# Bias and norm rows spread by TensorE, all weights in one transfer: a two-layer graph kernel on eight cores

## The chip, the cores and the metric

The kernel runs on all 8 cores of one Trainium2 chip. Each core computes 512 of the 4096 output rows and exchanges nothing with the others. The metric is the device time of one execution, in microseconds, set by the slowest core; the profile shows that core.

## The reference

Two graph layers, each with a layer norm and a relu in front and a residual around it. `adj` is 4096 by 4096, `x` is 4096 by 128, all float32.

```python
h = relu(layernorm(x))
x = x + (1 / (sum(adj, 1) + beta))[:, None] * (adj @ h + beta[:, None] * h) @ kernel + bias      # layer 0
h = relu(layernorm(x))
m = h @ W_msg + b_msg
p = sigmoid((m @ W_q) @ (m @ W_k).T / sqrt(128) + gate_bias)
agg = (p * adj * adj) @ m
u = relu(concatenate([h, agg], 1) @ W_upd + b_upd)
x = x + layernorm(u) * ln_gamma + ln_beta                                                        # layer 1
```

## The kernel before

Every core computes layer 0 for all 4096 nodes (it needs the messages of all of them) and layer 1 for its own 512. Nodes are cut in 8 blocks of 512, the core's own first. For each block `b` the core reads the 8 MB of transposed `adj` that belong to it: 32 chunks of 128 source nodes, taken in pairs as 16 units of 512 KB, or in quads of 1 MB for the first three blocks (`load_quad`). Units land in a ring of 10 places, `adj`, and SP issues the load of a unit only when its place is free, that is, when TensorE (or the engine that makes the low part) and VectorE's degree sum have used the unit ten places earlier (`place_free`). SP's order of DMAs is written out by hand: one quad after another, and behind some quads other loads, which are the parts of `x` (`X_AFTER_QUAD`), the weights and the rows.

A unit is multiplied in one of two ways. A native unit goes straight into float32 matmuls of 512 columns (line 446), each of which the profile shows as two records. The others are split: ScalarE copies the unit to a rounded high part (`adj_hi`, line 669), GpSimd or VectorE subtracts it for the low part (`adj_lo`, line 1057, and line 879), and TensorE makes three passes (lines 429, 430 and 433). All units of block 0 and the first four of block 1 are native; the fifth unit of block 1, in that block's third quad, is the first split one. VectorE adds every unit into `deg_ps` (line 865).

The start: TensorE makes 16 warm-up matmuls, ScalarE issues the load of `cols_sb` and later makes the first layer norm's output in 8 groups of four chunks (`h_group`, line 655, each group with a high part behind it, line 661). TensorE adds the diagonal (line 464) and follows the groups. When a block is complete, its sums are copied (`copy_sums`, line 688), multiplied with the first weight `W0` (`project`, lines 478 and 480), scaled and added to `x1` by VectorE (`residual`), normalised with GpSimd's help (`normaliser`), and turned into messages, while TensorE works on the next blocks. From block 2 on the gated sums of layer 1 run in between. GpSimd adds the first bias to `x1` once per block (`add_bias`, line 1050).

Six 128 by 128 weights lie in `w_sb` and 513 row values (first bias, update bias, gamma, beta, gate bias) in `rows_sb`, where every partition holds all of them. Before, they come in four transfers on SP's queue: behind the eighth quad (`FIRST_WEIGHT_AFTER_QUAD`) the first bias, broadcast to 128 partitions, and `W0`; behind the tenth (`WEIGHTS_AFTER_QUAD`) the other five weights; behind the eighteenth (`ROWS_AFTER_QUAD`) the other 385 row values, broadcast.

```python
sp.dma_start(BIAS0, rows[0:F].partition_broadcast(P)).then_inc(bias_landed, 16)
sp.dma_start(W0, weights[:, 0, :]).then_inc(w0_landed, 16)
```

Of the kernel before, what the change touches and what calls it, by code (L numbers as in the profile page):

```python
# [20 lines left out]
P = 128  # L21
N = 4096
F = 128
# [24 lines left out]
GROUP_SIZE = [QUAD] * GROUPS  # L48

X_AFTER_QUAD = {0: (1, 2), 1: (3,), 2: (4,), 3: (5,), 4: (6,), 5: (7,)}  # L50
FIRST_WEIGHT_AFTER_QUAD = 7
WEIGHTS_AFTER_QUAD = 9
ROWS_AFTER_QUAD = 17


GATED_FROM = 2
# [7 lines left out]
ACT = mybir.ActivationFunctionType  # L64
# [54 lines left out]
def gnn_kernel(nc, x, adj_t, weights, rows, cols, out):  # L119
    ctx = ExitStack()  # L120
    with ctx:
        def sb(name, shape, dt=F32):
            return ctx.enter_context(nc.sbuf_tensor(name, shape, dt))
# [4 lines left out]
        def sem(name):  # L128
            return ctx.enter_context(nc.semaphore(name))
# [29 lines left out]
        ident = sb("ident", [P, P])  # L159
        diagonal = sb("diagonal", [P, QUAD, P])  # L160
        ones = sb("ones", [P, 1])
        unused = sb("unused", [P, 1])
        minus_half = sb("minus_half", [P, max(GROUP_SIZE)])
        stats_sb = sb("stats_sb", [P, QUAD, 6])
# [20 lines left out]


        x_landed = [sem(f"x_landed{g}") for g in range(GROUPS)]
        w0_landed = sem("w0_landed")
        bias_landed = sem("bias_landed")
        w_landed = sem("w_landed")  # L190
        rows_landed = sem("rows_landed")
        cols_landed = sem("cols_landed")
        adj_landed = [sem(f"adj_landed{r}") for r in range(RING)]
        gate_adj_landed = [sem(f"gate_adj_landed{pr}") for pr in range(2)]
# [170 lines left out]
        @block.sync  # L365
        def _(sp):
            def place_free(b, k):

                before = place_of(b, k) - RING
                if before < 0:  # L370
                    return
                b, k = (before + PAIR) // UNITS, (before + PAIR) % UNITS
                if native(b, k):
                    sp.wait_ge(native_used, NATIVES.index((b, k)) + 1)
                else:
                    wait_lo(sp, (b, k))
                sp.wait_ge(deg_added, b * DEG_OPS + max(k, 1))

            def load_quad(b, q, source):
                first = place_of(b, PAIR * q) % RING  # L380
                place_free(b, PAIR * q)
                place_free(b, PAIR * q + 1)
                sp.dma_start(adj[:, first:first + 2, :, :].rearrange("p r a w -> p (r a) w"), source).then_inc(
                    adj_landed[first], 16)

            def load_unit(b, k, source):
                here = place_of(b, k) % RING
                place_free(b, k)
                sp.dma_start(adj[:, here, :, :], source).then_inc(adj_landed[here], 16)

            def load_x(g):
                sp.dma_start(group_cols(x1, g), group_cols(x, g)).then_inc(x_landed[g], 16)  # L392

            load_x(0)
            for pr in range(2):
                sp.dma_start(gate_pair(0, pr), adj_t[0, 0][:, pr * PAIR:(pr + 1) * PAIR, :]).then_inc(
                    gate_adj_landed[pr], 16)
            for d in range(BLOCKS * QUADS):
                b, q = d // QUADS, d % QUADS
                if whole(b):  # L400
                    if d:
                        load_quad(b, q, adj_t[b, q])
                else:
                    for pr in range(2):
                        load_unit(b, 2 * q + pr, adj_t[b, q][:, pr * PAIR:(pr + 1) * PAIR, :])
                for g in X_AFTER_QUAD.get(d, ()):
                    load_x(g)
                if d == FIRST_WEIGHT_AFTER_QUAD:
                    sp.dma_start(BIAS0, rows[0:F].partition_broadcast(P)).then_inc(bias_landed, 16)
                    sp.dma_start(W0, weights[:, 0, :]).then_inc(w0_landed, 16)  # L410
                if d == WEIGHTS_AFTER_QUAD:
                    sp.dma_start(w_sb[:, 1:6, :], weights[:, 1:6, :]).then_inc(w_landed, 16)
                if d == ROWS_AFTER_QUAD:
                    sp.dma_start(rows_sb[:, F:4 * F + 1], rows[F:4 * F + 1].partition_broadcast(P)).then_inc(
                        rows_landed, 16)
            for x_tail in range(IN_STREAM, BLOCKS):
                load_quad(BLOCKS, x_tail - IN_STREAM, adj_t[0, x_tail])
            for half in range(2):
                sp.wait_ge(out_ready, half + 1)
                sp.dma_start(half_cols(out, half), half_nodes(node_a, 0, half).rearrange("p a f -> p (a f)")).then_inc(  # L420
                    out_stored, 16)
            sp.wait_ge(out_stored, 32)
# [3 lines left out]
        def _(pe):  # L426
# [41 lines left out]
            def project(e):  # L468

                spare = agg_ps[:, e % 2, :]  # L470
                pe.wait_ge(sums_copied, e + 1)
                pe.wait_ge(deg_done, e + 1)
                if e == 0:
                    pe.wait_ge(w0_landed, 16)
                else:
                    pe.wait_ge(msgt_split, e)
                for a in range(QUAD):
                    pe.matmul(spare[:, a:a + 1], sub(deg_sb, a), ones[:, 0:1], start=True, stop=True)
                for a in range(QUAD):
                    mm = pe.matmul(sub(scr, a), sub(agg_sb, a), W0, start=True, stop=True)  # L480
                mm.then_inc(projected, 1)
# [107 lines left out]
                    query()  # L589


            pe.wait_ge(consts_ready, 2)
            pe.wait_ge(ident_ready, 1)
            for _ in range(WARM_UP):
                pe.matmul(scr[:, 0:P], ident[:, :], ident[:, :], start=True, stop=True)
            for b in range(BLOCKS):
                for k in range(UNITS):
                    if k == 0:
                        add_diagonal(b)
                    neighbour_sums(b, k)  # L600
                    if b == 1 and k == PE_G:
                        pe.wait_ge(w_landed, 16)
                        pe.matmul(logit_ps[:, 0, 0:F], WQ_T, WK_T, start=True, stop=True).then_inc(g_ready, 1)
                    for e, place in epilogues(b, k):
                        epilogue(e, place)
                    for pair in gate_stage(b, k, PE_LOGITS):
                        logits(*pair)
                    for pair in gate_stage(b, k, AGGREGATE):
                        aggregate(*pair)
# [30 lines left out]
        @block.scalar  # L640
        def _(act):
            act.dma_start(cols_sb[:, :], cols).then_inc(cols_landed, 16)

            def load_gate_adj(x, pr):
                act.wait_ge(pair_used, 2 * (x - 1) + pr + 1)
# [13 lines left out]
            def h_part_hi(g):  # L659
                act.wait_ge(h_ready, g + 1)  # L660
                act.activation(group_cols(h_hi, g), group_cols(msg, g), ACT.Copy).then_inc(h_hi_ready, 1)
# [74 lines left out]
            def sigmoid(x, pr):  # L736
                m = 2 * x + pr
                if m == 0:
                    act.wait_ge(rows_landed, 16)
                act.wait_ge(logit_ready, m + 1)  # L740
                act.activation(logits_of(m)[:, :, :], logits_of(m)[:, :, :], ACT.Sigmoid, bias=GATE_BIAS,  # L741
                               scale=float(F) ** -0.5).then_inc(sig_ready, 1)
# [21 lines left out]
            for g in range(GROUPS):  # L764
                h_group(g)
                if g:
                    h_part_hi(g - 1)
            h_part_hi(GROUPS - 1)
            for b in range(BLOCKS):
                for k in range(UNITS):  # L770
# [62 lines left out]
        def _(dve):  # L833
            dve.memset(ones[:, :], 1.0).then_inc(consts_ready, 1)
            dve.memset(minus_half[:, :], -0.5).then_inc(consts_ready, 1)

            def layer_stats(parts, n, ln):

# [72 lines left out]
            def own_terms():  # L911

                dve.wait_ge(own_copied, 1)
                dve.wait_ge(rows_landed, 16)
                dve.tensor_tensor(u1[:, :, :], u1[:, :, :], B_UPD.unsqueeze(1).broadcast_to([P, QUAD, F]),
                                  ALU.add).then_inc(u1_ready, 1)
                dve.wait_ge(h2_ready, 1)
                dve.tensor_tensor(nodes(x1, 0), nodes(x1, 0), BETA_LN.unsqueeze(1).broadcast_to([P, QUAD, F]),
                                  ALU.add).then_inc(beta_added, 1)
# [101 lines left out]
        def _(pool):  # L1021
# [1 line left out]
            pool.wait_ge(ident_zeroed, 1)  # L1023
            pool.affine_select(out=ident[:, :], in_=ident[:, :], compare_op=ALU.not_equal, fill=1.0, base=0,
                               pattern=[[-1, P]], channel_multiplier=1).then_inc(ident_ready, 1)
            pool.wait_ge(consts_ready, 2)
            def inv_std(n, ln, shifted):
                rows_n = ln[2].shape[1]
                pool.wait_ge(stats_ready, n + 1)
# [33 lines left out]
                    h_part_lo(g - 3)  # L1063
            for g in range(GROUPS - 3, GROUPS):
                h_part_lo(g)
            pool.wait_ge(bias_landed, 16)
            for b in range(BLOCKS):
                for k in range(UNITS):
                    if (b, k) in LO_POOL:
# [51 lines left out]
```

## Time and profile before

| | us |
|---|---|
| median of 3 runs (316.68 to 318.36) | 317.16 |
| the profiled execution | 314.4 |
| its span on the slowest core, core 1 | 312.2 |
| its spans on the eight cores | 307.1 to 312.2 |
| TensorE busy on core 1 | 292.3 (94%) |
| VectorE, GpSimd, ScalarE busy | 255.2, 235.0, 185.8 |
| moved by DMA | 77.72 MB, 249 GB/s over the span |

The span runs from the first to the last instruction of a core. The page divides it into 40 slices of 7.8 us; times within it count from the span's start. A wait is put down to the semaphore that came last. "Landing" is the time from the issue of a DMA to its completion. The granted clock is a share of 2.4 GHz.

### The profile page before, as it was taken

How to read it: one execution, taken by the hardware profiler on the slowest of the kernel's cores; microseconds unless marked ns; L12 is line 12 of the kernel's file. 1: busy time of each engine (PE TensorE's matmuls, PEld its weight loads, DVE VectorE, ACT ScalarE, POOL GpSimd, SP SyncE). 2: the span in 40 equal slices, each digit the busy share in tenths (PEclk: the TensorE clock that was granted, in tenths of full speed). 3: DMA queues.
4: the chain of work that ended last, by engine and by line, in shares of the span. 5: the costliest groups of instructions: out<-in, count | busy, mean ns of one | idle time of the engine just before them, and what ended most of it. 6: DMA issues, size and time to landing. Idle time of an engine off the chain costs nothing.

```text
span 312.2 us, 3854 instructions; the slowest of 8 cores (307.1 to 312.2 us)
## 1 busy us (share of the span) xinstructions
PE 292.3 (94%) x1179; PEld 201.5 (65%) x1179; DVE 255.2 (82%) x373; ACT 185.8 (60%) x277; POOL 235.0 (75%) x163
## 2 busy tenths in 40 slices
PE   7689979869999999999999999999999999999991
PEld 7334345537686757886687658866887668766541
DVE  1487955899899995999989995999999978994734
ACT  4275611571787554897369735976498746954631
POOL 3375850698688498997999999999999999950302
PEclk9979999968999999999999999999999999999997
DMA  6999999964998869999799977999899999940000
GB/s 157 372 258 395 205 323 350 316 242 142 275 275 306 295 218 270 185 335 288 240 282 304 286 301 131 332 325 369 252 175 347 299 287 262 322 202 0 0 0 34
DMA packets 19027, 77.72 MB, mean 249 GB/s; under 512 B 2240, under 2 KB 2880, under 8 KB 15808
## 3 DMA queue, kind: packets, MB, share of 16 engines
q1 hardware_dynamic: 17424, 72.23, 73.9%
q10 hardware_dynamic: 1584, 5.26, 7.1%
q8 instruction: 9, 0.15, 0.2%
q14 instruction: 10, 0.08, 0.1%
HBM read 77.22 MB, written 0.26 MB: 248 GB/s over the span
## 4 chain that ended last, share of the span: by engine, by line
PE 46%; DMA 20%; POOL 18%; DVE 7%; SPq 3%; issue 2%; ACT 2%; POOLq 0%; DVEq 0%; ACTq 0%
DMA adj<-in_adj_t 15%; POOL tile_lo L1057 13%; PE agg_ps L446 8%; PE agg_ps L433 7%; PE gate_agg_ps L537 7%; PE agg_ps L429 6%; PE agg_ps L430 6%; DMA x<-in_x 5%; DVE deg_ps L865 3%; POOL x L1050 1%; POOL ve_sb L1034 1%; SPq L392 1%; PE scr L492 1%; ACT tile_hi L669 1%; PE scr L480 1%
## 5 line engine op out<-in xcount | busy, mean ns | idle before, releaser
L1057 POOL TENSOR_TENSOR tile_lo<-adj,tile_hi 128x1024 fp32r<-128x1024 f32 x69 | 176.0, 2578 | 25.1 <-ACT tile_hi L669 24.8
L865 DVE TENSOR_TENSOR deg_ps<-deg_ps,adj 128x1024 f32<-128x1024 f32 x112 | 137.4, 1227 | 10.6 <-DMA adj<-in_adj_t 4.0
L669 ACT ACTIVATE tile_hi<-adj 128x1024 fp32r<-128x1024 f32 x89 | 92.4, 1054 | 45.3 <-DMA adj<-in_adj_t 25.0
L446 PE MATMUL agg_ps<-adj,msg 128*128 128x512 f32 x148 | 70.7, 619 | 5.7 <-ACT msg L655 3.3
L433 PE MATMUL agg_ps<-tile_lo,h_hi 128*128 128x512 f32 x178 | 70.9, 398 | 4.9 <-POOL tile_lo L1057 4.9
L429 PE MATMUL agg_ps<-tile_hi,h_hi 128*128 128x512 f32 x178 | 74.9, 421 | 0.0
L430 PE MATMUL agg_ps<-tile_hi,h_lo 128*128 128x512 f32 x178 | 69.7, 391 | 0.0
L446 PEld LDWEIGHTS agg_ps<-adj,msg 128*128 128x128 f32 x148 | 28.4, 198 | 37.8 <-issue 33.3
L433 PEld LDWEIGHTS agg_ps<-tile_lo,h_hi 128*128 128x128 f32 x178 | 33.6, 189 | 14.7 <-POOL tile_lo L1057 7.8
L429 PEld LDWEIGHTS agg_ps<-tile_hi,h_hi 128*128 128x128 f32 x178 | 33.7, 189 | 8.4 <-issue 2.6
L430 PEld LDWEIGHTS agg_ps<-tile_hi,h_lo 128*128 128x128 f32 x178 | 33.7, 189 | 8.4 <-issue 2.2
L879 DVE TENSOR_TENSOR tile_lo<-adj,tile_hi 128x1024 fp32r<-128x1024 f32 x20 | 36.0, 1802 | 2.1 <-ACT tile_hi L669 2.0
L1030 POOL TENSOR_SCALAR ve_sb<-mean_var_sb 128x4 f32<-128x4 f32 (+1 forms) x11 | 4.7, 427 | 29.5 <-DVE mean_var_sb L844 29.1
L655 ACT ACTIVATE msg<-x,agg_sb 128x128 f32<-128x128 f32 x32 | 13.2, 482 | 16.3 <-POOL agg_sb L1040 16.3
L537 PE MATMUL gate_agg_ps<-gate_adj,msg 128*128 128x512 f32 x48 | 22.6, 592 | 0.0
L741 ACT ACTIVATE logit_ps<-logit_ps,rows_sb 128x1024 f32<-128x1024 f32 x14 | 15.1, 1077 | 7.0 <-PE logit_ps L433 7.0
L862 DVE TENSOR_TENSOR deg_ps<-adj 128x1024 f32<-128x1024 f32 x7 | 14.6, 2085 | 3.6 <-DMA adj<-in_adj_t 2.8
L840 DVE BATCH_NORM_STATS2 agg_sb<-x 128x6 f32<-128x128 f32 x32 | 6.9, 279 | 12.2 <-DMA x<-in_x 12.2
L537 PEld LDWEIGHTS gate_agg_ps<-gate_adj,msg 128*128 128x128 f32 x48 | 9.1, 190 | 11.5 <-issue 11.5
L688 ACT ACTIVATE agg_sb<-agg_ps 128x512 f32<-128x512 f32 x7 | 4.2, 597 | 20.4 <-PE agg_ps L446 20.4
L1050 POOL TENSOR_TENSOR x<-x,rows_sb 128x512 f32<-128x512 f32 x8 | 14.2, 1777 | 1.5 <-DMA rows_sb<-in_rows 1.5
L931 DVE TENSOR_TENSOR gate_adj<-gate_adj,logit_ps 128x1024 f32<-128x1024 f32 x12 | 14.5, 1210 | 0.0
(116 smaller groups left out, 341.3 us busy)
## 6 DMA issues: line engine op xcount, KB each, us to landing
adj<-in_adj_t SPq DMA_DIRECT2D x80, 512.0 KB, 12.0
adj<-in_adj_t SPq DMA_DIRECT2D x25, 1024.0 KB, 12.7
gate_adj<-in_adj_t ACTq DMA_DIRECT2D x10, 512.0 KB, 10.9
x<-in_x SPq DMA_DIRECT2D x8, 256.0 KB, 11.4
gate_adj<-in_adj_t SPq DMA_DIRECT2D x2, 512.0 KB, 7.6
w_sb<-in_weights SPq DMA_DIRECT2D x1, 320.0 KB, 16.9
out<-node_a SPq DMA_DIRECT2D x2, 128.0 KB, 1.7
rows_sb<-in_rows SPq DMA_DIRECT2D x1, 192.5 KB, 8.9
```

The lines of the kernel that those rows point to most:

```text
L429: pe.matmul(dst, w_hi, m_hi, start=start, stop=False)
L430: pe.matmul(dst, w_lo, m_hi, start=False, stop=False)
L433: return pe.matmul(dst, w_hi, m_lo, start=False, stop=stop)
L446: mm = pe.matmul(dst, msg[:, c, :], adj_unit(b, k)[:, i, :], start=start, stop=stop)
L537: mm = pe.matmul(gate_agg_ps[:, :], msg[:, c, :], gate_pair(x, pr)[:, i, :], start=c == 0, stop=c == CHUNKS - 1)
L669: act.activation(tile_hi[:, tile_slot(unit), :, :], adj_unit(b, k), ACT.Copy).then_inc(hi_ready, 1)
L741: act.activation(logits_of(m)[:, :, :], logits_of(m)[:, :, :], ACT.Sigmoid, bias=GATE_BIAS, scale=float(F) ** -0.5).then_inc(sig_ready, 1)
L862: dve.tensor_tensor(deg_ps[:, :, :], adj_unit(b, 0), here, ALU.add).then_inc(deg_added, 1)
L865: dve.tensor_tensor(deg_ps[:, :, :], deg_ps[:, :, :], here, ALU.add).then_inc(deg_added, 1)
L879: dve.tensor_tensor(tile_lo[:, s, :, :], adj_unit(b, k), tile_hi[:, s, :, :].bitcast(F32), ALU.subtract).then_inc(lo_vector_ready, 1)
L1050: pool.tensor_tensor(here, here, BIAS0.unsqueeze(1).broadcast_to([P, GROUP_SIZE[g], F]), ALU.add).then_inc(bias_added, 1)
L1057: pool.tensor_tensor(tile_lo[:, s, :, :], adj_unit(b, k), tile_hi[:, s, :, :].bitcast(F32), ALU.subtract).then_inc(lo_pool_ready, 1)
```

## The change

The 513 row values come in one transfer of 2052 bytes into partition 0, issued by ScalarE at the start. Between the warm-up and the first diagonal TensorE waits for it and multiplies a column of ones with it, in two matmuls: 512 columns into `scr` and one column into `logit_ps`. ScalarE copies both back to `rows_sb` on all partitions after the second group of the first layer norm. Whoever needs a row waits for `rows_ready`. All six weights come in one transfer of 384 KB behind the eighth quad, and the first projection waits for that. The three other transfers on SP's queue are gone.

```diff
-FIRST_WEIGHT_AFTER_QUAD = 7
-WEIGHTS_AFTER_QUAD = 9
-ROWS_AFTER_QUAD = 17
+WEIGHTS_AFTER_QUAD = 7
...
+        ones_row = sb("ones_row", [1, P])
...
-                if d == FIRST_WEIGHT_AFTER_QUAD:
-                    sp.dma_start(BIAS0, rows[0:F].partition_broadcast(P)).then_inc(bias_landed, 16)
-                    sp.dma_start(W0, weights[:, 0, :]).then_inc(w0_landed, 16)
                 if d == WEIGHTS_AFTER_QUAD:
-                    sp.dma_start(w_sb[:, 1:6, :], weights[:, 1:6, :]).then_inc(w_landed, 16)
-                if d == ROWS_AFTER_QUAD:
-                    sp.dma_start(rows_sb[:, F:4 * F + 1], rows[F:4 * F + 1].partition_broadcast(P)).then_inc(
-                        rows_landed, 16)
+                    sp.dma_start(w_sb[:, :, :], weights).then_inc(w_landed, 16)
...
                 if e == 0:
-                    pe.wait_ge(w0_landed, 16)
+                    pe.wait_ge(w_landed, 16)
...
-            pe.wait_ge(consts_ready, 2)
+            pe.wait_ge(consts_ready, 3)
             pe.wait_ge(ident_ready, 1)
             for _ in range(WARM_UP):
                 pe.matmul(scr[:, 0:P], ident[:, :], ident[:, :], start=True, stop=True)
+            pe.wait_ge(rows_landed, 16)
+            pe.matmul(scr[:, :], ones_row[:, :], rows_sb[0:1, 0:4 * F], start=True, stop=True)
+            pe.matmul(logit_ps[:, 0, 0:1], ones_row[:, :], rows_sb[0:1, 4 * F:4 * F + 1], start=True,
+                      stop=True).then_inc(rows_spread, 1)
...
             act.dma_start(cols_sb[:, :], cols).then_inc(cols_landed, 16)
+            act.dma_start(rows_sb[0:1, :], rows.rearrange("(a r) -> a r", a=1)).then_inc(rows_landed, 16)
...
                 if m == 0:
-                    act.wait_ge(rows_landed, 16)
+                    act.wait_ge(rows_ready, 2)
...
                 if g:
                     h_part_hi(g - 1)
+                if g == 1:
+                    act.wait_ge(rows_spread, 1)
+                    act.activation(rows_sb[:, 0:4 * F], scr[:, :], ACT.Copy).then_inc(rows_ready, 1)
+                    act.activation(rows_sb[:, 4 * F:4 * F + 1], logit_ps[:, 0, 0:1], ACT.Copy).then_inc(rows_ready, 1)
...
             dve.memset(minus_half[:, :], -0.5).then_inc(consts_ready, 1)
+            dve.memset(ones_row[:, :], 1.0).then_inc(consts_ready, 1)
...
-                dve.wait_ge(rows_landed, 16)
+                dve.wait_ge(rows_ready, 2)
...
-            pool.wait_ge(bias_landed, 16)
+            pool.wait_ge(rows_ready, 2)
```

## Rows read from the trace of the kernel before

**Rows 1.** The cores' spans and mean granted clock.
```profile
core 1: 312.2 us, clock 0.977
...
core 4: 310.9 us, clock 0.988
```

**Rows 2.** A window of core 1: length, engines' busy us, clock, DMA share, GB/s.
```profile
66.00:99.50 33.50, 33.19 (x136) 23.96 (x137) 31.24 (x37) 19.65 (x28) 27.94 (x16) 0.91 0.77 247
```

**Rows 3.** The chain that ended last, in order of time: start, us, what.
```profile
8.32 17.09 DMA x<-in_x
...
36.74 16.75 DMA adj<-in_adj_t
53.52 2.01 ACT tile_hi L669 x2
```

**Rows 4.** Windows of 8 us of core 1, columns as in rows 2.
```profile
26.00:34.00 8.00, 8.00 (x20) 3.56 (x19) 7.69 (x27) 3.86 (x10) 5.77 (x10) 1.00 1.04 389
34.00:42.00 8.00, 7.37 (x18) 3.00 (x17) 7.16 (x7) 4.34 (x11) 6.57 (x8) 1.00 0.91 181
42.00:50.00 8.00, 6.25 (x24) 3.38 (x22) 3.79 (x4) 0.60 (x1) 2.49 (x2) 1.00 1.00 354
```

**Rows 5.** The DMA packets from 34 to 42 us; the size counts are cumulative.
```profile
DMA packets 471, 1.45 MB, mean 181 GB/s; under 512 B 58, under 2 KB 310, under 8 KB 310
```

**Rows 6.** DMA issues of the whole span: KB each, us to landing.
```profile
rows_sb<-in_rows SPq DMA_DIRECT2D x1, 192.5 KB, 8.9
rows_sb<-in_rows SPq DMA_DIRECT2D x1, 64.0 KB, 16.4
...
cols_sb<-in_cols ACTq DMA_DIRECT2D x1, 16.5 KB, 3.1
```

**Rows 7.** Timeline of SP's DMA issues: start, us, instruction.
```profile
25.95 0.50 SPq L409 DMA_DIRECT2D rows_sb<-in_rows  x1
...
33.29 3.29 SPq L412 DMA_DIRECT2D w_sb<-in_weights  x1
```

**Rows 8.** A window of 4 us of core 1, columns as in rows 2.
```profile
77.00:81.00 4.00, 3.96 (x23) 2.97 (x22) 3.83 (x5) 2.51 (x4) 0.23 (x1) 1.00 0.88 148
```

**Rows 9.** TensorE's timeline to 58 us; brackets: idle before, and who ended it.
```profile
8.75 1.13 PE L464 MATMUL agg_ps<-diagonal,msg 128*128 128x128 f32 x8 [0.57 <-ACT msg L655]
...
16.63 19.10 PE L446 MATMUL agg_ps<-adj,msg 128*128 128x512 f32 x40 [3.32 <-ACT msg L655]
...
36.36 7.13 PE L446 MATMUL agg_ps<-adj,msg 128*128 128x512 f32 x16 [0.63 <-DMA adj<-in_adj_t]
...
46.13 3.70 PE L446 MATMUL agg_ps<-adj,msg 128*128 128x512 f32 x8 [1.75 <-DMA adj<-in_adj_t]
...
49.67 0.95 PE L478 MATMUL agg_ps<-ones,deg_sb 128*128 128x1 f32 x8
...
57.07 0.50 PE L433 MATMUL agg_ps<-tile_lo,h_hi 128*128 128x512 f32 x1 [1.55 <-POOL tile_lo L1057]
```

**Rows 10.** ScalarE's timeline, columns as in rows 9.
```profile
3.81 0.20 ACT L761 ACTIVATE unused<-cols_sb 128x1 f32<-128x1 f32 x1 [1.36 <-DMA cols_sb<-in_cols]
...
16.91 1.63 ACT L655 ACTIVATE msg<-x,agg_sb 128x128 f32<-128x128 f32 x4
...
23.23 1.65 ACT L655 ACTIVATE msg<-x,agg_sb 128x128 f32<-128x128 f32 x4 [2.10 <-POOL agg_sb L1040]
...
43.53 0.60 ACT L688 ACTIVATE agg_sb<-agg_ps 128x512 f32<-128x512 f32 x1 [3.71 <-PE agg_ps L446]
```

**Rows 11.** TensorE's waits and windows behind them, first core 1, then core 4.
```profile
66.27 0.80 PE L433 MATMUL agg_ps<-tile_lo,h_hi 128*128 128x512 f32 x1 [2.85 <-POOL tile_lo L1057]
71.00:72.00 1.00, 1.00 (x4) 0.45 (x3) 1.00 (x1) 0.00 (x0) 1.00 (x2) 0.50 0.00 0
...
65.71 0.50 PE L433 MATMUL agg_ps<-tile_lo,h_hi 128*128 128x512 f32 x1 [2.83 <-POOL tile_lo L1057]
66.00:67.00 1.00, 1.00 (x5) 0.76 (x5) 1.00 (x2) 1.00 (x4) 1.00 (x1) 1.00 0.95 221
```

More of the change, by code:

```diff
@@ L187, in gnn_kernel @@
         x_landed = [sem(f"x_landed{g}") for g in range(GROUPS)]
-        w0_landed = sem("w0_landed")
-        bias_landed = sem("bias_landed")
         w_landed = sem("w_landed")
         rows_landed = sem("rows_landed")
+        rows_spread = sem("rows_spread")
+        rows_ready = sem("rows_ready")
         cols_landed = sem("cols_landed")
@@ L1025, in _ @@
                                pattern=[[-1, P]], channel_multiplier=1).then_inc(ident_ready, 1)
-            pool.wait_ge(consts_ready, 2)
+            pool.wait_ge(consts_ready, 3)
             def inv_std(n, ln, shifted):
```

## Prediction

> **What bounds the kernel now.** I began with the spans. Core 1 ends last, at 312.2 us in an execution of 314.4 us, so 2.2 us lie around the span; core 4 comes next at 310.9 us [rows 1]. Seconds, not shares, then: windows as long as one block of the steady work takes. In the first of them, from 66 us, TensorE is busy 33.19 of 33.5 us [rows 2], and in none of the six behind it less. So from there to the end the kernel is a fixed amount of TensorE work, and nothing that only makes DMA, VectorE or GpSimd easier shows there. A gain must come from before 66 us or from the short tail, which the change leaves alone.
>
> So I read the chain of waits backwards from 66.27 us, where TensorE's solid run begins. TensorE waited there for a low part made by GpSimd [rows 11], which goes back through a layer norm and VectorE to ScalarE's first high part at 53.52 us, which had waited for a piece of adj that was issued at 36.74 us and took 16.75 us [rows 3]. The fixed work between that landing (53.5 us) and TensorE's solid run (66.27 us) is 12.8 us. The reader should see that this piece, the third quad of block 1, is the hinge of the start: if it lands earlier by some time, everything behind it starts earlier by that time, as long as TensorE itself arrives in time.
>
> Why did it need 16.75 us? It was the stream that was slow. In the 8 us from 26 us the core's DMA engines moved 389 GB/s and from 42 us 354 GB/s, but from 34 to 42 us only 181 GB/s, although the engines were busy 0.91 of that time [rows 4]. In this stretch 252 packets (310 less 58) were between 512 and 2048 bytes [rows 5]. The only transfers with such rows in flight then are the broadcast of the first bias and the first weight, 64 KB each in 128 rows of 512 bytes: 256 packets. The broadcast was issued at 25.95 us, with the weight right behind it, and landed 16.4 us later, at the end of the slow stretch [rows 6, 7]. A second broadcast (192.5 KB in rows of 1540 bytes, behind the 18th quad) leaves the same mark: from 77 to 81 us the rate is 148 GB/s [rows 6, 8].
>
> **The change, part by part.** *The two 512-byte transfers leave the stream.* The slow stretch moved 1.45 MB [rows 5]. At the rate behind it (354 GB/s) that needs 4.1 us instead of 8, so 3.9 us are lost; at the rate ahead of it (389 GB/s) 3.7 us, so 4.3 us lost [rows 4]. Since the engines idled for 0.09 of the stretch, 0.7 us may have another reason: at least 3.2 us. The bias's own 64 KB go as well (0.2 us at 354 GB/s). The first weight's 64 KB now ride in rows of 3072 bytes. The nearest row for these is the transfer of the other five weights, 320 KB in rows of 2560 bytes, which lies in the stretch from 42 us that ran at 354 GB/s [rows 4, 6], so I charge no more than their bytes. The stream reaches the hinge quad earlier by 3.4 to 4.5 us; I take 3.5, near the lower end, because a transfer has landed only when the slowest of the engines is done.
>
> The Trainium skill ("DMA: Bandwidth & Descriptors", Specifications) puts the smallest transfer at line rate at 512 bytes. By that rule the 128 KB would cost 0.4 us and the change would gain 0.2 us. The trace disagrees: 181 GB/s while such packets go through.
>
> *All weights move ahead of the ninth and tenth quads.* That is 256 KB more ahead of these two, 0.7 us at 354 GB/s, and nothing ahead of the hinge quad, which stood behind all weights already. The ninth quad still comes 2.8 us earlier (3.5 less 0.7). TensorE stood still 1.75 us for it at 46.13 us [rows 9], and that wait goes. SP issues fewer DMAs: the weights' issue at 33.29 us held SP for 3.29 us, and the hinge quad was issued right behind it [rows 7, 3]. An earlier issue is hidden by the full stream. The projection now waits for all weights, but it starts only at 49.67 us [rows 9], and weights that are issued at 26 us land ahead of the ninth quad, which lands at 46 us already now.
>
> *Does TensorE arrive in time?* Its first two high-part passes end at 55.52 us (57.07 less the wait of 1.55). Without the wait of 1.75 us and the one of 0.63 us at 36.36 us they end at 53.1 us [rows 9]. The first low part moves from 57.07 to 53.6 us, so TensorE will still wait about 0.5 us for it. The hinge decides, with little to spare: if the low part came earlier than 53.1 us, TensorE itself would be late. That caps what reaches the end at 4.0 us.
>
> *TensorE's two new matmuls.* The nearest rows are four 512-column matmuls in 3.70 us and four one-column matmuls in 0.95 us [rows 9]: 0.92 and 0.24 us, together 1.2 us. They fall between the warm-up and the first diagonal, where TensorE waited 0.57 us for ScalarE, so the first diagonal starts 0.6 us later; behind it TensorE waits 3.32 us for the next group [rows 9]. Cost nothing, and 0.6 us if that wait were gone.
>
> *ScalarE* issues one more DMA (0.5 us, as SP's issue of the broadcast [rows 7]), ahead of a wait of 1.36 us that lasts until the column table lands [rows 10]. Behind the second group it makes two copies: 0.60 us as for the 512-wide copy of the sums, and 0.20 us as for its smallest activation [rows 10]. The third group comes 0.8 us later, and the wait of 2.10 us ahead of the fifth swallows the delay [rows 10]. TensorE starts on the second group at 16.63 us and needs four matmuls (3.7 us) for it [rows 9]; ScalarE ends the third group at 18.5 us plus 0.8. Cost nothing; 0.8 us if TensorE did wait. VectorE's third memset is off every path.
>
> *GpSimd* no longer waits for the first bias; what it does next waits for high parts that hang on the hinge. Gain nothing.
>
> *The second broadcast disappears:* about 2.3 us of stream time (4 us at 148 GB/s would be 1.7 us at 354 [rows 4, 8]). TensorE in that window is busy 33.19 of 33.5 us [rows 2]. Gain nothing, at most the 0.3 us that is left.
>
> **Sum:** -3.5 us for the hinge, all else hidden. Core 1: 312.2 - 3.5 = 308.7 us, execution 310.9 us. The median of the runs shown is 317.16 us, 2.8 us above the profiled one; I carry the difference over: 317.16 - 3.5 = 313.7 us, 313.2 to 313.8 with the bounds (4.0 and 3.4 us). A measurement here tells about 0.5% (1.6 us) from no change.
>
> **The rivals.** *The clock takes part of it back.* Behind its 2.85 us wait that ends at 66.27 us core 1 ran at a granted clock of 0.50, the 1.2 GHz level, until past 71 us, a loss of about 3.0 us (half of 66 to 72 us). Core 4 had the same kind of wait, 2.83 us, and kept 1.00, the 2.4 GHz level [rows 11]. This wait stays, since its length hangs on the hinge and not on the stream. If the clock now falls on core 4 too, that core ends at 310.9 - 3.5 + 3.0 = 310.4 us, and the run takes 1.7 us more than forecast: 315.4 us. For it: core 1. Against it: core 4.
>
> *The clock gives more.* If on core 1 the clock does not fall, core 4 is last at 307.4 us, and the time is 312.4 us, or 311.9 with the upper bound of the gain; a little less if the waits at 36 and 46 us cost other cores their clock too.
>
> *The small rows are innocent.* If the slow stretch came from something else at that time, the change gives back only bytes, 0.2 us, and stays within 0.5%: 317.0 us. By the 512-byte rule of the Trainium skill ("DMA: Bandwidth & Descriptors", Specifications) it would go this way. Against it: the second broadcast slows its own stretch in the same way [rows 8].
>
> *The row lands late, and the kernel gets slower.* The row of 2052 bytes now gates TensorE's first real matmul. The nearest transfer, issued by ScalarE at the same place, took 3.1 us [rows 6]; the slowest in the chain, an x transfer of the start on SP's queue, took 17.09 us [rows 3]. With two matmuls of 1.2 us behind it, a row that lands at 10.9 us uses up the waits of 0.57 and 3.32 us, and the 0.5 us at the hinge make it 11.4 us. A landing at 18.3 us (17.09 us behind an issue at 1.2, which is 3.81 less 3.1 plus 0.5 [rows 10, 6, 7]) costs 6.9 us: 320.6 us. Against it: it goes through ScalarE's queue, ahead of everything heavy.
>
> **How the numbers follow.** Forecast (3.4 to 4.0 us reach the end, clocks as now) 0.52; clock takes part back 0.20, half of it below 315.6; clock gives more 0.10; small rows innocent 0.10; row late 0.08. Faster by over 0.5%: 0.52 + 0.10 + 0.10 = 0.72. Same: 0.10 + 0.10 = 0.20. Slower: 0.08. The range goes from 311.4 (clock gives more, upper bound, other cores too) to 316.8 us, which leaves out the last two cases. The likeliest case alone is 313.2 to 313.8 us.
>
> **What would show it.** The stretch from 34 to 42 us above 330 GB/s with no packets of 512 bytes; ScalarE's first high part at about 50 us instead of 53.52; TensorE's wait at 46 us gone; its solid run from about 62.8 us. The two new matmuls end before 10 us, and the third group's activations start near 17.7 us. I am wrong if the slow stretch stays, if the first diagonal starts after 12 us, or if the high part comes early and the solid run does not.

## The result, and the profile after

The changed kernel takes 313.37 us (median of 11 runs) beside 316.86 us for the kernel before (11 runs): a ratio of 0.9895, 95% interval 0.9868 to 0.9922. The forecast was 313.7 us. The number was met, but one term behind it was charged to the wrong work, and it was too large; the runs below show that. Ratios are taken from the fast runs alone, while a median in the table below is over all runs, so the two do not always divide (e3).

The two profiled executions must not be subtracted: before it took 314.4 us, less than any of the eleven runs, and after it was the slowest of eleven (315.7 us). So stages are compared, over all eight cores. These are the spans after, a core per row:

```profile
core 0: 313.5 us, clock 0.985
core 1: 310.6 us, clock 0.991
...
core 4: 306.9 us, clock 0.983
```

Core 0 is last now. Its windows of the start and two of the middle (columns as in [rows 2]), and in the next fence its packets from 34 to 42 us:

```profile
26.00:34.00 8.00, 6.70 (x16) 2.77 (x16) 6.71 (x19) 3.94 (x10) 5.36 (x11) 1.00 0.97 273
34.00:42.00 8.00, 8.00 (x20) 3.38 (x20) 7.17 (x14) 5.54 (x15) 6.75 (x9) 1.00 1.02 331
42.00:50.00 8.00, 7.33 (x29) 4.03 (x27) 5.08 (x5) 0.60 (x1) 2.98 (x3) 1.00 0.99 332
...
198.00:231.50 33.50, 32.49 (x141) 23.13 (x140) 29.98 (x36) 21.69 (x31) 31.02 (x14) 1.00 0.99 279
231.50:265.00 33.50, 32.65 (x142) 23.65 (x141) 28.57 (x36) 22.30 (x27) 32.98 (x18) 1.00 0.95 285
```

```profile
DMA packets 452, 2.65 MB, mean 331 GB/s; under 512 B 50, under 2 KB 50, under 8 KB 178
```

The slow stretch is gone. Core 0 moves 331 GB/s from 34 to 42 us, where it had 220, and no core has a packet between 512 and 2048 bytes there; core 1 had 252 [rows 5]. Core 1 itself, the core of [rows 4], moves 301 GB/s instead of 181:

```profile
34.00:42.00 8.00, 6.44 (x16) 2.40 (x14) 5.78 (x12) 5.02 (x13) 7.05 (x10) 1.00 1.00 301
```

Over all cores the mean rate of this stretch rose from 215 to 318 GB/s. Then core 0's timelines, of ScalarE and of TensorE:

```profile
4.13 0.20 ACT L759 ACTIVATE unused<-cols_sb 128x1 f32<-128x1 f32 x1 [1.12 <-DMA cols_sb<-in_cols]
...
17.05 0.57 ACT L768 ACTIVATE rows_sb<-scr 128x512 f32<-128x512 f32 x1
17.52 0.15 ACT L769 ACTIVATE rows_sb<-logit_ps 128x1 f32<-128x1 f32 x1
17.57 1.64 ACT L653 ACTIVATE msg<-x,agg_sb 128x128 f32<-128x128 f32 x4
...
52.01 2.00 ACT L667 ACTIVATE tile_hi<-adj 128x1024 fp32r<-128x1024 f32 x2 [7.08 <-DMA adj<-in_adj_t]
```

```profile
7.97 1.12 PE L590 MATMUL scr<-rows_sb,ones_row 1*128 1x512 f32 x2
8.93 0.27 PE L591 MATMUL logit_ps<-rows_sb,ones_row 1*128 1x1 f32 x2
9.13 1.16 PE L457 MATMUL agg_ps<-diagonal,msg 128*128 128x128 f32 x8
...
16.77 15.67 PE L439 MATMUL agg_ps<-adj,msg 128*128 128x512 f32 x32 [3.04 <-ACT msg L653]
33.73 10.57 PE L439 MATMUL agg_ps<-adj,msg 128*128 128x512 f32 x24 [1.30 <-DMA adj<-in_adj_t]
...
45.86 3.70 PE L439 MATMUL agg_ps<-adj,msg 128*128 128x512 f32 x8 [0.67 <-DMA adj<-in_adj_t]
...
55.58 0.51 PE L426 MATMUL agg_ps<-tile_lo,h_hi 128*128 128x512 f32 x1 [0.33 <-POOL tile_lo L1060]
...
64.77 0.50 PE L426 MATMUL agg_ps<-tile_lo,h_hi 128*128 128x512 f32 x1 [2.83 <-POOL tile_lo L1060]
```

The two matmuls (7.97 and 8.93 us) follow the warm-up without a wait, so the row is there in time. The hinge (ScalarE's first high part) is at 52.01 us on core 0, which had it at 53.55 us before. The wait of 2.83 us ahead of the solid run is still there.

The table sets the stages of all kernels side by side: "hinge" is the mean over the eight cores of the start of that first high part, "rate" the mean of the cores from 34 to 42 us. Both come from one profiled execution of each kernel. The runs e1 to e4, e5 to e8 and e9 to e12 each shared a chip and their runs of the kernel before (medians 316.48, 314.51 and 314.89 us).

| kernel | bias broadcast | hinge us | rate GB/s | median us | ratio to before (95%) |
|---|---|---|---|---|---|
| before, first profile | yes | 52.80 | 215 | 316.86 | 1 |
| after, first profile | no | 51.13 | 318 | 313.37 | 0.9895 (0.9868 to 0.9922) |
| e1 before again | yes | 54.56 | 204 | 316.14 (one run) | |
| e2 after again | no | 51.21 | 326 | 313.12 | 0.9913 (0.9882 to 0.9944) |
| e3 rows part alone | no | 51.88 | 321 | 314.03 | 0.9902 (0.9867 to 0.9938) |
| e4 weights part alone | yes | 53.45 | 242 | 316.44 | 0.9995 (0.9967 to 1.0023) |
| e5 after, broadcast added | yes | 53.28 | 218 | 314.63 | 1.0002 (0.9971 to 1.0032) |
| e6 after, 512-byte rows added | no | 50.25 | 318 | 312.59 | 0.9925 (0.9899 to 0.9951) |
| e7 after, second broadcast kept | no | 49.49 | 326 | 312.26 | 0.9923 (0.9896 to 0.9949) |
| e8 after, filled wait | no | 50.38 | 324 | 310.77 | 0.9877 (0.9841 to 0.9913) |
| e9 rows part, five weights late | no | 48.42 | 332 | 311.30 | 0.9885 (0.9867 to 0.9903) |
| e10 as e9, filled wait | no | 48.32 | 332 | 310.11 | 0.9840 (0.9817 to 0.9862) |
| e11 as e10, first wait filled too | no | 48.95 | 327 | 310.90 | 0.9875 (0.9858 to 0.9892) |
| e12 as e8, again | no | 50.19 | 325 | 311.94 | 0.9899 (0.9869 to 0.9929) |

### The profile page after: what moved, and what is told of

It reads as the page before. It is cut to its first block, busy times and chain, and to the rows that moved or that the text cites. A ratio compares the mean times of both kernels' runs of the same rounds, so it can differ in the third digit from the quotient of the medians.

```text
span 313.5 us, 3863 instructions; the slowest of 8 cores (305.7 to 313.5 us)
## 1 busy us (share of the span) xinstructions
PE 293.5 (94%) x1183; PEld 200.7 (64%) x1183; DVE 255.1 (81%) x374; ACT 187.2 (60%) x279; POOL 233.7 (75%) x163
## 4 chain that ended last, share of the span: by engine, by line
PE 43%; DMA 28%; POOL 16%; DVE 4%; SPq 3%; ACT 2%; issue 2%; POOLq 0%; DVEq 0%; ACTq 0%
DMA adj<-in_adj_t 20%; POOL tile_lo L1060 13%; PE agg_ps L439 8%; DMA x<-in_x 8%; PE agg_ps L426 6%; PE gate_agg_ps L530 6%; PE agg_ps L422 6%; PE agg_ps L423 6%; DVE deg_ps L868 2%; SPq L391 1%; PE scr L485 1%; ACT tile_hi L667 1%; PE logit_ps L422 1%; SPq L382 1%; PE logit_ps L426 1%
## 5 line engine op out<-in xcount | busy, mean ns | idle before, releaser
L439 PE MATMUL agg_ps<-adj,msg 128*128 128x512 f32 x148 | 70.0, 615 | 5.0 <-ACT msg L653 3.0
L426 PEld LDWEIGHTS agg_ps<-tile_lo,h_hi 128*128 128x128 f32 x178 | 33.5, 188 | 16.0 <-POOL tile_lo L1060 9.1
L422 PEld LDWEIGHTS agg_ps<-tile_hi,h_hi 128*128 128x128 f32 x178 | 33.5, 188 | 8.1 <-issue 2.4
L882 DVE TENSOR_TENSOR tile_lo<-adj,tile_hi 128x1024 fp32r<-128x1024 f32 x20 | 35.3, 1766 | 1.6 <-ACT tile_hi L667 1.6
L1033 POOL TENSOR_SCALAR ve_sb<-mean_var_sb 128x4 f32<-128x4 f32 (+1 forms) x11 | 5.4, 492 | 29.0 <-DVE mean_var_sb L847 28.6
L1033 POOL TENSOR_SCALAR agg_sb<-agg_sb 128x4 f32<-128x4 f32 x8 | 1.9, 234 | 16.3 <-DVE agg_sb L847 16.2
```

The source lines that it names most:

```text
L422: pe.matmul(dst, w_hi, m_hi, start=start, stop=False)
L426: return pe.matmul(dst, w_hi, m_lo, start=False, stop=stop)
L439: mm = pe.matmul(dst, msg[:, c, :], adj_unit(b, k)[:, i, :], start=start, stop=stop)
L882: dve.tensor_tensor(tile_lo[:, s, :, :], adj_unit(b, k), tile_hi[:, s, :, :].bitcast(F32), ALU.subtract).then_inc(lo_vector_ready, 1)
```

## The experiments

**Both kernels again (e1, e2).** The kernels are unchanged.

> The kernel before, once more, for a second profile. Both theories: nothing changes. If the slow stretch belongs to the 512-byte rows, the DMA rate falls below 200 GB/s again for about 4 us between 34 and 42 us on every core, and the first split high part starts at 52 to 54.5 us on all cores (mean of the first profile 52.8 us). If that stretch was an accident of one execution, it is not there.

> The changed kernel, once more. Ratio to before 0.989 as in the first comparison. The first profile after had the first split high part at a mean of 51.1 us over the cores, only 1.7 us earlier than before, where the prediction said 3.5. If that execution was a late one (it was the slowest of eleven), this profile has it at 49.5 to 50.5 us; if the stream really gains only 1.7 us, at 51 us again, and the rest of the gain has another place.

Core 1's window, packets and first high part (ScalarE's timeline) in the kernel before, a fence for each view; behind them window and high part of the same core in the changed one:

```profile
34.00:42.00 8.00, 8.00 (x20) 3.59 (x19) 7.44 (x12) 5.10 (x13) 6.84 (x9) 1.00 0.66 183
```

```profile
DMA packets 433, 1.46 MB, mean 183 GB/s; under 512 B 49, under 2 KB 268, under 8 KB 268
```

```profile
53.82 2.00 ACT L669 ACTIVATE tile_hi<-adj 128x1024 fp32r<-128x1024 f32 x2 [7.88 <-DMA adj<-in_adj_t]
```

```profile
34.00:42.00 8.00, 8.00 (x20) 3.58 (x19) 7.50 (x14) 5.82 (x15) 7.24 (x9) 1.00 0.99 322
```

```profile
50.23 2.01 ACT L667 ACTIVATE tile_hi<-adj 128x1024 fp32r<-128x1024 f32 x2 [4.58 <-DMA adj<-in_adj_t]
```

The slow stretch belongs to the kernel before (204 GB/s over the cores again). The hinge moves by 1.7 us between the first two profiles and by 3.4 us between these two. The changed kernel's hinge was the same in both (51.13 and 51.21 us), so it was not a late execution after; the kernel before differs, by 1.8 us from one execution to another.

**One part alone (e3, e4).** Rows spread by matmuls, weights in two transfers as before; and the reverse.

The first, against the changed kernel:

```diff
-WEIGHTS_AFTER_QUAD = 7
+FIRST_WEIGHT_AFTER_QUAD = 7
+WEIGHTS_AFTER_QUAD = 9
...
                 if d == WEIGHTS_AFTER_QUAD:
-                    sp.dma_start(w_sb[:, :, :], weights).then_inc(w_landed, 16)
+                    sp.dma_start(w_sb[:, 1:6, :], weights[:, 1:6, :]).then_inc(w_landed, 16)
...
+                if d == FIRST_WEIGHT_AFTER_QUAD:
+                    sp.dma_start(W0, weights[:, 0, :]).then_inc(w0_landed, 16)
```

The second, against the kernel before:

```diff
-WEIGHTS_AFTER_QUAD = 9
+WEIGHTS_AFTER_QUAD = 7
...
-                    sp.dma_start(W0, weights[:, 0, :]).then_inc(w0_landed, 16)
...
-                    sp.dma_start(w_sb[:, 1:6, :], weights[:, 1:6, :]).then_inc(w_landed, 16)
+                    sp.dma_start(w_sb[:, :, :], weights).then_inc(w_landed, 16)
```

> Only the rows part of the change: the rows come as one row spread by two matmuls, the weights come in two transfers as before (first weight in 512-byte rows behind the eighth quad, the others behind the tenth). If every 512-byte row costs the stream alike, this brings about half: 1.6 to 2.2 us (ratio 0.993 to 0.995). If the broadcast, which reads one address again and again, is the dear one, it brings most of the 3.3 us (ratio 0.990 to 0.991). If small rows are innocent: 0 to 0.2 us.

> Only the weights part: all six weights in one transfer behind the eighth quad, the two broadcasts as before. If every 512-byte row costs alike, 1.3 to 1.8 us (ratio 0.994 to 0.996). If only the broadcast is dear, 0 to 0.4 us (ratio 0.999 to 1.000). If moving 256 KB ahead of the ninth quad costs something, slower by up to 0.7 us.

The rows part alone gives the whole gain, the weights part nothing. First the packets of core 0 from 34 to 42 us with the rows part alone, then window, packets and first high part of core 5 with the weights part alone:

```profile
DMA packets 509, 2.67 MB, mean 334 GB/s; under 512 B 58, under 2 KB 186, under 8 KB 192
```

```profile
34.00:42.00 8.00, 7.72 (x18) 3.06 (x17) 7.00 (x12) 4.61 (x12) 6.57 (x8) 1.00 0.96 169
```

```profile
DMA packets 391, 1.35 MB, mean 169 GB/s; under 512 B 42, under 2 KB 169, under 8 KB 273
```

```profile
54.22 2.00 ACT L667 ACTIVATE tile_hi<-adj 128x1024 fp32r<-128x1024 f32 x2 [9.53 <-DMA adj<-in_adj_t]
```

In the first, 128 packets of 512 bytes (186 less 58), all of the first weight, pass at 334 GB/s. In the second, 127 such packets, all of the broadcast, leave 169 GB/s. Same size, same count, other price.

**The dear transfer added (e5), and its control (e6).** One more transfer of 64 KB in 128 rows of 512 bytes behind the weights, into a buffer that nothing reads.

The added transfer of e5, then that of e6 (the lines for the buffer and for SP's wait at the end are left out):

```diff
+                    sp.dma_start(spare[:, :], rows[0:F].partition_broadcast(P)).then_inc(spare_landed, 16)
```

```diff
+                    sp.dma_start(spare[:, :], weights[:, 0, :]).then_inc(spare_landed, 16)
```

> The changed kernel with one more transfer behind the weights: the first bias, broadcast again in 128 rows of 512 bytes, into a buffer that nothing reads. If the broadcast is what the change removed, the slow stretch and the late first split high part (53 to 54.5 us) are back and the ratio to before is 0.998 to 1.001. If the second broadcast or the engines' waits were the gain, the ratio stays at 0.990 to 0.992.

> The same, but the 128 rows of 512 bytes are those of the first weight, each from its own address. If repeating one address is the cost, this costs only its bytes, 0.2 us: ratio 0.990 to 0.992 and a high part near 51.4 us. If 512-byte rows as such cost, half of the gain goes: 0.995.

Core 7's window, packets and first high part, in three fences with the broadcast (e5), then in three with the control (e6):

```profile
34.00:42.00 8.00, 8.00 (x20) 3.55 (x19) 7.28 (x12) 4.95 (x13) 7.23 (x10) 1.00 0.94 201
```

```profile
DMA packets 443, 1.60 MB, mean 201 GB/s; under 512 B 50, under 2 KB 175, under 8 KB 303
```

```profile
52.87 2.00 ACT L672 ACTIVATE tile_hi<-adj 128x1024 fp32r<-128x1024 f32 x2 [6.97 <-DMA adj<-in_adj_t]
```

```profile
34.00:42.00 8.00, 8.00 (x20) 3.56 (x19) 7.44 (x7) 3.86 (x10) 7.84 (x10) 1.00 0.99 318
```

```profile
DMA packets 575, 2.55 MB, mean 318 GB/s; under 512 B 65, under 2 KB 193, under 8 KB 321
```

```profile
50.38 2.00 ACT L672 ACTIVATE tile_hi<-adj 128x1024 fp32r<-128x1024 f32 x2 [7.47 <-DMA adj<-in_adj_t]
```

One broadcast of 64 KB takes back the whole gain (1.0002 against 0.9925) and puts the hinge 3.0 us later (53.28 against 50.25 us). The same bytes in rows of the same size from 128 addresses cost nothing that the times show: 0.9925 beside 0.9923 for e7, which has no such rows (its hinge is 0.8 us earlier, in one execution of each). With e3 and e4 this puts the cause on the transfer with the repeated source. What about it is dear was not separated: the broadcasts also read another array (`rows`) than the control (`weights`), and all eight cores make theirs, so it is not shown that one core alone would pay.

**The second broadcast kept (e7).** The rows from the update bias on are broadcast once more behind the eighteenth quad, and their users wait for it.

```diff
+                if d == 17:
+                    sp.wait_ge(rows_ready, 2)
+                    sp.dma_start(rows_sb[:, F:4 * F + 1], rows[F:4 * F + 1].partition_broadcast(P)).then_inc(
+                        again_landed, 16)
```

> The changed kernel, but the second broadcast (192.5 KB behind the eighteenth quad) stays, and the sigmoid and the last terms wait for it. The prediction's theory: it lies under TensorE's work, so its absence brings nothing, and the ratio is that of the change, 0.990 to 0.992. Rival: it is part of the gain, 0.993 to 0.997.

Core 1's window of the slow part that this transfer makes:

```profile
72.00:74.00 2.00, 1.95 (x12) 1.36 (x11) 1.97 (x2) 1.42 (x3) 0.00 (x0) 1.00 0.73 54
```

The stream falls to 54 GB/s, TensorE is busy 1.95 of 2.00 us, and the ratio is that of e6 on the same chip. Under TensorE's work the same kind of transfer costs nothing that can be measured here.

**The wait ahead of the solid run filled (e8, e12).** Nine matmuls of the identity, with results that nothing reads.

```diff
                         pe.matmul(logit_ps[:, 0, 0:F], WQ_T, WK_T, start=True, stop=True).then_inc(g_ready, 1)
+                        for _ in range(FILL):
+                            pe.matmul(logit_ps[:, 1, 0:P], ident[:, :], ident[:, :], start=True, stop=True)
```

> The changed kernel with nine matmuls of the identity, results unread, ahead of TensorE's wait at 62 to 65 us (about 2.2 us of work in a wait of up to 2.85 us). If the lower granted clock behind that wait is caused by the wait and costs up to 1.6 us on most cores, the clock stays at 1.00 there and the ratio falls to 0.986 to 0.988. If the clock's fall there does not reach the end, or the filling delays the cores whose wait is short, the ratio stays at 0.990 to 0.993.

> The filling alone, once more, on the same chip as the three others: 0.986 to 0.989 as before; if its lead over the change was chance, 0.990 to 0.993.

Core 0 in e2: TensorE's wait, and windows ahead of its end and behind it. Then core 0 in e8: TensorE's timeline with the filling, and a window behind the wait:

```profile
63.22 0.80 PE L426 MATMUL agg_ps<-tile_lo,h_hi 128*128 128x512 f32 x1 [2.86 <-POOL tile_lo L1060]
```

```profile
63.00:64.00 1.00, 0.78 (x2) 0.68 (x3) 1.00 (x1) 1.00 (x2) 1.00 (x2) 0.50 0.90 303
67.00:68.00 1.00, 1.00 (x3) 0.36 (x2) 0.90 (x2) 0.00 (x0) 1.00 (x1) 0.50 0.08 33
```

```profile
58.67 2.17 PE L603 MATMUL logit_ps<-ident 128*128 128x128 f32 x18
62.12 0.50 PE L427 MATMUL agg_ps<-tile_lo,h_hi 128*128 128x512 f32 x1 [0.81 <-POOL tile_lo L1063]
```

```profile
64.00:65.00 1.00, 1.00 (x5) 0.46 (x4) 1.00 (x1) 0.00 (x0) 1.00 (x2) 1.00 0.88 311
```

Unfilled, the granted clock stood at 0.50 (1.2 GHz) behind this wait on six of eight cores of the first profile after, for a loss of 1.7 us each (half the time at that level), and on three of eight in e9. Filled, it stood at 1.00 (2.4 GHz) from 60 to 72 us on all eight cores in each of four profiles (e8, e10, e11, e12). On the chip of e8 the ratio is 0.9877 beside 0.9925 and 0.9923 for e6 and e7; on that of e9 to e12 it falls from 0.9885 to 0.9840 with the filling. The second run of the filling alone gave 0.9899, above what was expected, with no plain changed kernel on that chip beside it. So 0.4% is likely, and not measured to the tenth.

**The other weights behind the hinge quad (e9, e10), and the first wait filled too (e11).**

The first edit is that of e9 against e3, the second that of e11 against e10; e10 has the first and the filling of e8.

```diff
-WEIGHTS_AFTER_QUAD = 9
+WEIGHTS_AFTER_QUAD = 12
```

```diff
                     neighbour_sums(b, k)
+                    if b == 0 and k == 1:
+                        for _ in range(FILL_FIRST):
+                            pe.matmul(logit_ps[:, 1, 0:P], ident[:, :], ident[:, :], start=True, stop=True)
```

> Rows as in the change; the first weight alone behind the eighth quad, and the other five weights (320 KB) behind the thirteenth quad, which is behind the quad that holds the first split unit. If the stream's bytes ahead of that quad set the start, the high part starts 0.9 us earlier than in the change (320 KB at 340 GB/s), and the ratio to before is lower than the change's by 0.002 to 0.003 (0.988 to 0.990). If TensorE's own arrival has become the bound, or the later quads' landing, the ratio is that of the change.

> The late weights and the nine filling matmuls together. If the two gains are independent, the ratio is 0.985 to 0.987; if the earlier quad only makes the wait longer, that of the filling alone.

> As the run before, and eight more filling matmuls (2 us) in TensorE's wait of 1.4 to 4.7 us behind the second unit. The stream sets the start, so the higher clock in block 0 brings little: within 0.002 of the run before. Rival: TensorE's use of the first units sets when the seventh and eighth quads are issued, so a clock that stays at 1.00 there gives up to 1.5 us more (0.980 to 0.982).

Core 0's high part in e10:

```profile
48.07 2.00 ACT L674 ACTIVATE tile_hi<-adj 128x1024 fp32r<-128x1024 f32 x2 [4.55 <-DMA adj<-in_adj_t]
```

With 320 KB less ahead of it the hinge is at 48.4 us, 1.8 us before e12 on the same chip, where 0.9 us was expected; where the other 0.9 us come from was not followed. With the filling the ratio is 0.9840 (0.9817 to 0.9862), 310.11 us: the fastest kernel here, its interval below those of e9 and e12 on the same chip. Filling the first wait as well brings nothing: its hinge is not earlier, which fits a start that the stream sets. But the ratio, 0.9875, is 0.0035 above that of e10, where 0.002 at most was expected; that miss was not followed.

## Why the prediction was right, and where it was not

*The hinge.* Right. TensorE's solid run follows the first high part by the same time in these profiles: 65.54 less 52.80 us before, 63.88 less 51.13 us after, 67.30 less 54.56 us in e1, 61.17 less 48.42 us in e9, means over the cores, all 12.7 or 12.8 us. On core 1, which the prediction followed, the high part was forecast at about 50 us and the solid run from 62.8 us; they came at 51.84 and 64.58 us in the first profile after, and at 50.23 and 62.98 us in e2.

*The cap of 4.0 us* was argued wrongly. It took TensorE's arrival at the first low part, with 0.5 us to spare, as the limit. After the change six of the eight cores have no wait left there (0.33 us on core 0, 0.34 us on core 7), and the solid run still follows the hinge by 12.7 us, in e9 as well, where the hinge is 4.4 us ahead of the first profile before. TensorE's lateness is taken up in the wait ahead of the solid run: on core 6 it went from 2.77 to 1.53 us, and on core 1 of e9 only 0.41 us are left.

*"The two 512-byte transfers leave the stream"* is the step that failed. It charged the slow stretch to all 252 small packets and called the repeated source and the short rows one cause. The first weight's rows cost nothing (e3, e6); the broadcast alone makes the stretch (e4, e5). So half of the change, the one transfer for the weights, is worth nothing, which the prediction did not see. That this did no harm to the sum is luck: the change took both away at once. A row of the prediction's own could have told them apart: the second broadcast slowed its stretch to 148 GB/s with rows of 1540 bytes [rows 8], so what the two slow stretches have in common is the repeated source and not the 512 bytes.

*The Trainium skill's rule* ("DMA: Bandwidth & Descriptors", Specifications), that transfers of 512 bytes and more run at line rate, was set aside too early. For rows from different addresses the trace agrees with it: 334 GB/s on core 0 of e3 with 128 of them in the stretch, beside 331 GB/s on core 0 of the first profile after with none. For rows that all come from one address it differs: 201 GB/s on core 7 of e5.

*The size of the term.* 3.5 us were forecast for the hinge. Measured are 1.7 and 3.4 us in the two pairs of profiles and 3.0 us between e5 and e6. The prediction read one core of one execution, and the stretch lasts longer on some cores and in some executions than in others: core 1, with 181 GB/s, was the worst of the eight (up to 244 GB/s on core 2). The rate after, forecast above 330 GB/s, is 318 GB/s in the mean and 301 GB/s on core 1. So it is in part luck that the median fell by 3.5 us, just the size of the term: in the profiles of that comparison the hinge moved by 1.7 us, and on the chip of e6 and e7 the medians fell by 1.9 and 2.3 us.

*From hinge to end.* Core 0 of the first profile after shows what "a fixed amount of TensorE work" left out: from 131 us on it was busy 32.49 to 32.92 us of 33.5 us in four windows, and it ended 248.7 us behind the start of its solid run, where the others took 242.8 to 246.0. That core's later losses, more than its start (0.9 us behind the mean), made that execution late. The slowest core is chosen by such losses as well as by the start. This may be why a hinge that is 2.5 to 3 us earlier (the mean of the two pairs, and e6 against e5) came out as 1.9 to 3.5 us in the medians (e6 and the first comparison); it was not tried.

*What was costed at nothing* was nothing: 1.16 us for the two matmuls (forecast 1.2), the first diagonal at 9.13 us, the third group at 17.57 us (forecast 17.7), and still 3.04 us of wait ahead of the second group's matmuls at 16.77 us (3.32 us in [rows 9]). The second broadcast was free (e7). The wait at 46 us is gone on core 1, as forecast, but TensorE waits there for earlier quads instead, 3.2 us in all after 2.4 us before. These are the last of them and the place of the old wait, core 1 of the first profile after:

```profile
41.92 3.70 PE L439 MATMUL agg_ps<-adj,msg 128*128 128x512 f32 x8 [0.29 <-DMA adj<-in_adj_t]
45.46 1.05 PE L457 MATMUL agg_ps<-diagonal,msg 128*128 128x128 f32 x8
46.35 3.60 PE L439 MATMUL agg_ps<-adj,msg 128*128 128x512 f32 x8
```

On core 0 the two waits shrank, from 1.75 and 1.41 us before to 1.30 us (at 33.73 us) and 0.67 us. All of them lie ahead of the hinge.

*The rivals.* The row landed in time. The two rivals of the clock each show in part. Core 4, which had kept its clock [rows 11], now fell to 0.50 for a loss of 1.7 us:

```profile
65.00:66.00 1.00, 1.00 (x3) 0.48 (x2) 1.00 (x1) 0.43 (x1) 1.00 (x2) 0.50 0.96 377
```

Core 1 lost 1.7 us where it had lost 3.4 us (windows of 1 us). Over the eight cores the loss is 10.2 us in both first profiles, on five of them before and on six after, so in sum the clock neither took back nor gave. The other rival, that small rows are innocent, held for the weight's rows and not for the bias's.

## What to carry to other kernels

A small constant that is broadcast by DMA from one row can cost a busy stream 3 us for 64 KB, as it did here. Load the row once and spread it with a matmul, or put the broadcast where compute covers it, and look at the rate of the stretch that holds it, not at its bytes. Before two transfers are blamed for one slow stretch, run each alone: size, count and timing were the same here, and only one of them was dear.

## What was not expected of the hardware

The price of the broadcast is not the same everywhere. In e4 it slowed six cores (core 5 above), and on core 0 this is the same stretch, with the same 128 packets, and the high part behind it:

```profile
34.00:42.00 8.00, 7.83 (x18) 3.53 (x19) 7.03 (x14) 5.82 (x15) 6.61 (x9) 1.00 1.03 361
```

```profile
DMA packets 628, 2.89 MB, mean 361 GB/s; under 512 B 72, under 2 KB 200, under 8 KB 333
```

```profile
51.63 2.00 ACT L667 ACTIVATE tile_hi<-adj 128x1024 fp32r<-128x1024 f32 x2 [6.26 <-DMA adj<-in_adj_t]
```

Core 3 went the same way (372 GB/s, high part at 51.74 us). What these two cores had that the six others lacked stays open; it was not tried. From the means of e5 and e6 the usual loss can be estimated at 0.31 us of one engine per packet: 100 of 318 GB/s lost over 8 us are 2.5 us of all 16 engines, for 128 packets. That is what the stream lost, and not always what a packet took. By the packet records of e4's trace the 128 packets took 398 ns each in the mean on core 5, and the engines were busy 0.96 of the stretch. On core 7, slowed as well, they took 25 ns each, no more than on core 0 (27 ns), and the engines were busy only 0.69 of it:

```profile
34.00:42.00 8.00, 8.00 (x15) 3.45 (x16) 6.97 (x13) 4.34 (x11) 5.89 (x8) 0.79 0.69 217
```

So on some cores the lost time lies in the packets, and on others the engines stand still; what sends it one way or the other is open.
